# Adding the key bias on VectorE instead of by two one-row matrix products

## What was changed

The two bias products of each tile go. VectorE adds the bias (held on all partitions) as it moves the keys from PSUM to SBUF, ScalarE squares the keys from SBUF after that, and ScalarE's own copy of the keys goes. In VectorE's turn the addition comes first, ahead of the multiplication of the tile two turns back, and the sums of squares move behind the running maxima. The bias must now stay in its buffer, so a quarter of a later weight is loaded over tables that are no longer needed.

```diff
@@ TensorE, keys_1
-                three_passes(PS[0:n_rows, bank, :], tile_of(t, n_rows), (w_hi[:, 0:2 * D], w_lo[:, 0:2 * D]))
-                pe.matmul(PS[0:n_rows, bank, 0:D], ones_r[:, 0:n_rows], b_hi, start=False, stop=True, skip_group_check=True)
-                pe.matmul(PS[0:n_rows, bank, 0:D], ones_r[:, 0:n_rows], b_lo, start=False, stop=True, skip_group_check=True)\
+                three_passes(PS[0:n_rows, bank, :], tile_of(t, n_rows), (w_hi[:, 0:2 * D], w_lo[:, 0:2 * D]))\
                     .then_inc(pe_k1.sem, 1)
@@ ScalarE, key_squares_1
-                wait(act, pe_k1, b * CT + t)
+                wait(act, dve_k1b, b * CT + t)
                 wait(act, dve_k1ss, b * CT + t - 1)
-                act.activation(squared[0:n_rows, :, 0:HD], PS[0:n_rows, bank, 0:D].rearrange("p (h d) -> p h d", h=H),
+                act.activation(squared[0:n_rows, :, 0:HD], centred(t)[0:n_rows, :].rearrange("p (h d) -> p h d", h=H),
                                ACT.Square, scale=HD ** -0.5).then_inc(act_k1s.sem, 1)
-                wait(act, pe_k1T, b * CT + t - 3)
-                act.copy(centred(t)[0:n_rows, :], PS[0:n_rows, bank, 0:D]).then_inc(act_k1c.sem, 1)
                 wait(act, pe_pv, (B + b - 2) * CT + t)
@@ VectorE
+            def biased_keys(b, t):
+                n_rows = rows_in(1, t)
+                wait(dve, pe_k1, b * CT + t)
+                wait(dve, pe_k1T, b * CT + t - 3)
+                dve.tensor_tensor(centred(t)[0:n_rows, :], PS[0:n_rows, t % 2, 0:D], bk_x1[0:n_rows, :], ALU.add)\
+                   .then_inc(dve_k1b.sem, 1)
+
@@ VectorE, normal_keys
                 wait(dve, pool_k1r, b * CT + t)
-                wait(dve, act_k1c, b * CT + t)
+                wait(dve, act_k1s, b * CT + t)
@@ VectorE, one turn
+                    if key and X == 1:
+                        biased_keys(key[0], key[1])
                     if X == 1 and tile_at(first, u, KEY + 2):
                         normal_keys(*tile_at(first, u, KEY + 2)[:2])
-                    if key and X == 1:
-                        key_sums(key[0], key[1])
...
                         if score and score[1] == CT - 1:
                             running_maximum(X, *score)
+                    if key and X == 1:
+                        key_sums(key[0], key[1])
@@ buffers and setup
-        cosT = sb("cosT", [P, R])
-        sinT = sb("sinT", [P, R])
-        causal = sb("causal", [P, S])
+        tables = sb("tables", [P, 2 * R + S])
+        cosT, sinT, causal = tables[:, 0:R], tables[:, R:2 * R], tables[:, 2 * R:2 * R + S]
+        wop_b = tables[:, 0:D]
...
-            act.copy(b_hi, bk_x1[0:1, :]).then_inc(act_whi, 1)
-            act.copy(ones_r, ones[0:1, :]).then_inc(act_whi, 1)
...
-            dve.tensor_tensor(b_lo, bk_x1[0:1, :], b_hi.bitcast(F32), ALU.subtract).then_inc(dve_wlo, 1)
```

More of the change, by code:

```diff
@@ L179, in build @@
         q_hi, q_lo = (sb(n, [P, 2, W], F32R) for n in ("q_hi", "q_lo"))
-        b_hi, b_lo = (w[0:1, 2 * D:3 * D] for w in (w_hi, w_lo))
-        ones_r = w_hi[0:1, 3 * D:3 * D + P]
         keyT = sb("keyT", [P, 3, KC, CR])
@@ L329, in build @@
             .rearrange("p (r d) -> p r d", r=3)
-        wop_x1 = [wop_a[:, 0], wop_a[:, 1], wop_a[:, 2], bk_x1[:, :]]
+        wop_x1 = [wop_a[:, 0], wop_a[:, 1], wop_a[:, 2], wop_b[:, :]]
         mdiag = sb("mdiag", [P, 7, P])
@@ L425, in build @@
         act_yh, pe_vd, dve_vd = sem("act_yh"), sem("pe_vd"), sem("dve_vd")
-        pe_k1, act_k1c, act_k1s, dve_k1ss = step("pe_k1"), step("act_k1c"), step("act_k1s"), step("dve_k1ss")
+        pe_k1, dve_k1b, act_k1s, dve_k1ss = step("pe_k1"), step("dve_k1b"), step("act_k1s"), step("dve_k1ss")
         pool_k1v, pool_k1r, dve_k1n, pe_k1T, act_k1T = (
@@ L521, in _ @@
             sp.dma_start(wop_a, a["wop_x1"][:, 0:3]).then_inc(sp_wop, 16)
-            sp.wait_ge(act_whi, 4)
-            sp.wait_ge(dve_wlo, 2)
+            wait(sp, dve_x, 5 * NT - 1)
             sp.dma_start(wop_x1[3], a["wop_x1"][:, 3]).then_inc(sp_wop, 16)
-            wait(sp, dve_x, 5 * NT - 1)
             sp.dma_start(x_out, x[0:R, :, :].rearrange("p j d -> p (j d)")).then_inc(sp_xs, 16)
@@ L1089, in _ @@
             wait(pe, dve_q1m, NT - 1)
-            pe.wait_ge(dve_wlo, 3)
+            pe.wait_ge(dve_wlo, 2)
             wait(pe, dve_x, 5 * NT - 1)
@@ L1931, in _ @@
                    .then_inc(dve_kd, 1)
-            dve.wait_ge(act_whi, 4)
-            dve.tensor_tensor(b_lo, bk_x1[0:1, :], b_hi.bitcast(F32), ALU.subtract).then_inc(dve_wlo, 1)
+            dve.wait_ge(act_whi, 2)
             dve.tensor_tensor(w_lo[:, D:2 * D], wv_x1, w_hi[:, D:2 * D].bitcast(F32), ALU.subtract)
```

## What the kernel has to compute

```python
kv = jnp.concatenate([y_main @ Wk + bk, y_main @ Wv + bv], axis=-1)
kv = kv.reshape(b, s2, H, 2 * HD)
k = _ln(kv[..., :HD], kn_w, kn_b)      # mean and variance over the 16 numbers of a head
v = kv[..., HD:]
qT = q.transpose(0, 2, 1, 3)
ctx = _attn(qT, k.transpose(0, 2, 1, 3), v.transpose(0, 2, 1, 3))
```

## The kernel as it stood

| | |
|---|---|
| median of 3 runs | 2686.92 us (2686.19 to 2689.51) |
| profiled execution, its own time / span | 2689.84 / 2687.9 us |
| busy share of the span, PE / DVE / ACT / POOL | 92 / 74 / 61 / 66 % |
| 2000 to 2100 us, busy PE / DVE / ACT / POOL | 94.35 / 79.83 / 85.85 / 84.02 us |
| granted TensorE clock there | 1.00 |
| L1743, VectorE's split of three tiles of context, one | 0.54 us |
| L2202, GpSimd's power, one | 3.345 us |

### Profiler output for the unedited kernel

The page is one execution under the profiler, slowest core; times in us unless marked ns, Lnnn a source line. Parts: engine busy times, 40 slices in busy tenths (PEclk is TensorE's granted clock), DMA queues, the critical chain, the costliest instruction groups (busy, mean ns, idle before and its releaser), DMA issues.

```text
span 2687.9 us, 54722 instructions
## 1 busy us (share of the span) xinstructions
PE 2465.0 (92%) x16858; PEld 1707.7 (64%) x16858; DVE 1986.1 (74%) x2978; ACT 1652.3 (61%) x4971; POOL 1785.6 (66%) x979
## 2 busy tenths in 40 slices
PE   6898999999999999999997888699999999999798
PEld 4566767777777777777764666455555555555555
DVE  4355898888888888888889356568787887877554
ACT  3334766667666666666763113278888888888411
POOL 1044788888888888888886212398888888888200
PEclk9699999999999999999999999699999999999899
DMA  4001000000000000000001200100000000000100
GB/s 144 0 32 35 13 24 18 24 24 19 24 19 24 19 24 18 24 24 18 18 10 41 73 8 1 31 21 19 16 19 19 17 19 16 19 19 2 74 4 11
DMA packets 51489, 66.12 MB, mean 25 GB/s; under 512 B 4852, under 2 KB 48312, under 8 KB 49720
## 3 DMA queue, kind: packets, MB, share of 16 engines
q1 hardware_dynamic: 51224, 62.79, 7.8%
HBM read 58.85 MB, written 3.93 MB: 23 GB/s over the span
## 4 chain that ended last, share of the span: by engine, by line
PE 72%; DVE 13%; issue 6%; ACT 6%; POOL 2%; DVEq 1%; DMA 0%; SPq 0%; ACTq 0%; POOLq 0%
PE PS L753 10%; PE PS L680 8%; PE PS L682 8%; PE PS L681 8%; PE PS L790 8%; PE PS L564 5%; PE PS L815 3%; PE PS L1129 3%; PE PS L769 3%; PE PS L744 2%; DVE big L1704 2%; PE PS L880 2%; PE PS L734 2%; DVE ssr L1664 2%; DVE big L1771 2%
## 5 line engine op out<-in xcount | busy, mean ns | idle before, releaser
L2202 POOL TENSOR_TENSOR rkr<-ssr,nhalf 125x16 f32<-125x16 f32 x192 | 640.1, 3345 | 123.6 <-DVE ssr L1755 121.9
L2185 POOL TENSOR_TENSOR rkr<-vek,nhalf 125x16 f32<-125x16 f32 x192 | 597.3, 3111 | 17.9 <-issue 2.0
L680 PE MATMUL PS<-w_hi,c_hi 128*125 128x512 f32 x960 | 491.5, 512 | 13.2 <-ACT c_hi L1312 5.0
L1664 DVE TENSOR_REDUCE ssr<-big 125x4 f32<-125x512 f32 x448 | 297.3, 681 | 175.9 <-ACT big L1264 172.8
L682 PE MATMUL PS<-w_hi,c_lo 128*125 128x512 f32 x960 | 380.8, 397 | 0.0
L681 PE MATMUL PS<-w_lo,c_hi 128*125 128x512 f32 x960 | 380.2, 396 | 0.0
L1270 ACT ACTIVATE xT<-PS 125x128 f32<-125x128 f32 x640 | 181.4, 283 | 250.2 <-PE PS L682 249.1
L1264 ACT ACTIVATE big<-PS 125x512 f32<-125x512 f32 x448 | 273.0, 615 | 95.8 <-DVE ssr L1664 94.5
L753 PE MATMUL PS<-big,keyT 128*125 (+3 forms) x768 | 324.8, 545 | 0.6 <-ACT big L1299 0.6
L1693 DVE TENSOR_TENSOR big<-big 125x896 f32<-125x896 f32 (+1 forms) x264 | 289.5, 1097 | 15.1 <-ACT big L1299 10.3
L1326 ACT ACTIVATE big<-big 125x896 f32<-125x896 f32 (+1 forms) x288 | 275.7, 958 | 17.9 <-DVE big L1771 13.9
(11 more groups left out here) (290 smaller groups left out, 5258.4 us busy)
## 6 DMA issues: line engine op xcount, KB each, us to landing
big<-in_ctxT_dram SPq DMA_DIRECT2D x128, 187.5 KB, 2.4
big<-in_ctx_dram SPq DMA_DIRECT2D x64, 187.5 KB
big<-in_w_dram SPq DMA_DIRECT2D x1, 2560.0 KB, 9.1
big<-in_wq_x_dram SPq DMA_DIRECT2D x1, 2048.0 KB, 8.2
big<-in_wo_x_dram SPq DMA_DIRECT2D x1, 2048.0 KB, 16.9
vo_out<-vo SPq DMA_DIRECT2D x1, 2048.0 KB, 6.3
vo<-vo_out SPq DMA_DIRECT2D x1, 2048.0 KB, 7.7
big<-in_factors_dram SPq DMA_DIRECT2D x1, 2048.0 KB, 8.7
```

The lines of the kernel that those rows point to most:

```text
L680: pe.matmul(out, l_hi, r_hi, start=True, stop=False)
L1664: dve.tensor_reduce(ssr[0:CR, t % 2, 4 * n:4 * n + 4], sqr[0:CR, (sum(SUMS[:t]) + i) % 2, :].rearrange("p (h d) -> p h d", h=4), AX.X, ALU ...
L2185: pool.tensor_tensor(rkr[0:CR, t % 6, :], vek[0:CR, t % 2, :], nhalf[0:CR, 0:H], ALU.pow)\
L2202: pool.tensor_tensor(rkr[0:n_rows, t % 6, :], ssr[0:n_rows, t % 2, :], nhalf[0:n_rows, 0:H], ALU.pow)\
```

## Expected

TensorE was taken to set the pace around the change, with VectorE's addition and multiplication joining its loop. Per batch 1.7 us lost against some 0.6 gained, +1.1 us, 16 times +18 us, setup about 1 us less: 2704 us, 2678 to 2740.

## On the chip

New time over old: 1.034, so slower.

The changed kernel takes 2783.16 us (median of 4 runs, 2772.67 to 2785.1), the kernel before 2688.22 us: the ratio is 1.034 (95% interval 1.0323 to 1.0357), 3.4% slower, some 95 us. The profiled execution took 2772.67 us, with a span of 2770.8 us.

What follows compares the result with a forecast made beforehand.

Steps and rivals of the forecast that it cites:

- The loop: Each ordinary turn: transposes, scores, key passes, then VectorE's addition and multiplication and hand-overs, 3.44 us, weighted values hidden under a wait.
- ordinary turns: Tiles without once-per-batch work: each gains only 0.07 us, some 0.6 us per batch.
- The price of the products: Bias products removed from TensorE: 0.43 us per tile, 192 times, 82 us if nothing else waited.
- GpSimd: GpSimd's work per tile: at 3.3 us it stays just below the pace.
- The clock: TensorE's clock: the prediction has no term for it and prices an undisturbed tile at 3.51 us.
- The once-per-batch turns: VectorE's work besides the ordinary loop delays the next product's consumer: 1.7 us per batch.
- splits: Context splits on VectorE: about 0.2 us on each of two tiles per batch.
- last maximum: The last maximum of a batch on VectorE: about 0.7 us of delay.
- output: The reciprocal and its multiplication on VectorE: about 0.4 us per batch.
- spreading: Maxima and their spreading on VectorE: about 0.2 us per batch.

## Review

### Why the direction was right and the size wrong

The prediction was 2704 us, 2678 to 2740, some 17 us slower than before; measured, the change cost 95 us. Its sum held two terms at nothing, the wait for GpSimd and the fall of the clock, and they were 76 of the 95 us.

**The main cause** is where the addition stands in VectorE's turn: ahead of the multiplication of the keys two turns back. VectorE executes in order, so the multiplication, and with it TensorE's transposes, waits for this turn's product. With the two turned round and nothing else changed, the kernel takes 2668 us instead of 2783 us, against 2687 us before. That order accounts for 115 us, more than the whole loss; the work moved to VectorE does not (VectorE is busy for 88% of the stage in the faster order, 77% in the slower). Part of it came through the two terms below: in the faster order no power of GpSimd took more than 3.11 us, and the mean granted clock in the stage was 0.98 instead of 0.92.

**The loop (right in kind).** The prediction said that transposes, scores, key passes, addition and multiplication would form one loop of 3.44 us and that the weighted values would hide under a wait, so that the 0.43 us of products would be nearly lost. Measured, 3.49 us per ordinary turn against 3.51 before, with a wait of 0.33 us ahead of each pair of transposes. So ordinary turns gained 0.02 us, not 0.07. One reading under it was wrong. The multiplication of the kernel before was said to be finished well ahead, during the scores of the turn before. In the trace the one at 2018.49 us ended at 2018.92, after the scores (2016.21 to 2017.89), and the transposes of the same tile began 0.54 us later; in the next turn the distance was 0.13 us:

```profile
2019.46 0.41 PE L744 MATMUL PS<-ident,big 109*128 109x109 f32 x2
```


**The price of the products (right as a bound, not reached).** The prediction put 82 us on the removed products if nothing else waited. With the products left out of the kernel before and nothing in their place, the kernel took 2645 us, 42 us less.

**GpSimd (wrong, the mechanism was missed).** The prediction said that GpSimd, at 3.3 us per tile, stays just below the pace. It judged a rate and forgot the delay: the change also moved the sums of squares behind the subtraction and the maximum, some 2 us later, and one power per batch takes 5.24 us. VectorE waited 1.56 us for it and TensorE 2.07. With the clock held up by twelve idle transposes in each long wait, that turn took 5.23 us instead of 3.51, 1.7 us per batch or about 27 us in all. With the sums back at the start of the turn the changed kernel took 2728 us: the wait was gone, and one of the falls of the clock with it.

**The clock (wrong, an assumption that was not stated).** Every duration of the sum was one at 2.4 GHz, which held before, when the longest wait of TensorE for VectorE was 1.4 us. After the change three turns of twelve had waits of 1.9 to 2.1 us, and after most of them (27 of 33 from 1850 to 2450 us) the scores and passes that followed ran in part at a granted clock of 0.50, 1.2 GHz, which then took up to twice the time (the first pass 1.31 instead of 0.74 us). The mean in the stage fell from 1.00 to 0.92. Twelve idle transposes laid into each of these waits gave back 36 us, 2747 us instead of 2783, although that kernel had two new stops of TensorE, of open cause, which cost some 11 us. The Trainium skill, "TensorE: Matmul & The Clock Gate", section "HAM oscillation — how this bites in real kernels", describes this for a kernel with a longer wait, for DMA, behind every tile: the array is throttled again and each next tile starts at half rate. This trace agrees in the effect, with 0.50 granted after a wait of 1.86 us; it differs in that the waits here are shorter and 6 of the 33 left the scores at full rate.

**The once-per-batch turns (right in sum, wrong in parts).** The prediction had +1.7 us per batch for splits, last maximum, output and spreading, net of the ordinary turns +1.1 us, or +18 us in all. With the sums at their old place and the clock held up by filling, the measured excess was 1.3 us per batch and 20 us in all (2707 us, where the forecast was 2704). In that kernel the parts came near those forecast too: 0.69 us for the last maximum with the turn ahead of it (0.7 forecast), 0.41 for the output (0.4), 0.25 in one turn with a split (0.2 in each of two), nothing around the spreading (0.2), and the ordinary turns gave back about 0.1 instead of 0.6. With the sums late, as the change was made, and the clock held up they were others: 0.67 for the last maximum, 0.16 for the output, nothing for the splits, 0.57 in the turns around the spreading. That the total came within 3 us of 2704 is partly luck, for a smaller cost and a smaller gain made up for each other.

**The account.** From 2783 us: putting the sums back and filling the two waits that are left with idle transposes comes to 2707 us, 76 us less; the remaining 20 us over the kernel before are the once-per-batch turns. The two removed terms overlap, for each long wait also brings a fall of the clock: the filling alone (of all three waits) gives 36 us, the sums alone 56, both 76. The upper end of the predicted range, 2740 us, had room for less than half of them.

### What to carry to other kernels

Before work is moved onto an in-order engine, look at what stands behind it in that engine's turn: if that needs nothing of this turn, put it first, for here the same instructions in the other order were 4% apart. Price a moved step twice, by its duration and by when its result is now ready, and check the slowest instance of the engine it feeds (5.24 us), not its mean (3.3 us). A sum of waits on TensorE should be looked through for single long ones: here 0.33 us per tile left the clock alone, and about 2 us three times per batch brought it down, which cost at least 36 us more.

### What had not been expected of the hardware

- The clock did not always fall after a long wait. Timeline of TensorE in the changed kernel, two batches on:

```profile
2138.30 0.43 PE L738 MATMUL PS<-ident,big 125*128 125x125 f32 x2 [1.98 <-DVE big L1759]
2138.57 1.67 PE L747 MATMUL PS<-big,keyT 128*125 x4
```

  A wait of 1.98 us here left the scores at 1.67 us, one of 1.86 us in another batch brought them to 2.63. From 1850 to 2450 us, 27 of the 33 waits of 1.75 to 2.09 us were followed by slower scores. With VectorE's order turned round it was 8 of 15 waits of 1.85 to 1.89 us and none of 11 of 1.50 to 1.79; in the kernel before with its bias products left out, 1 of 26 waits of 1.40 to 1.79. Twelve turns in succession of the changed kernel therefore took from 51.6 to 56.1 us.
- The power on GpSimd took 2.90 us in most turns of the changed kernel, 2.90 to 3.55 in the kernel before, and once per batch 5.24 and 4.89; with VectorE's order turned round none took more than 3.11 us. It is not the shape. In the kernel before, the long power is that of the last tile of a batch, which has 109 rows; in the changed kernel that tile takes 2.90 us, and the long one is a tile of 125 rows. The tiles of 109 rows, before and then changed:

```profile
L2202 POOL TENSOR_TENSOR rkr<-ssr,nhalf 109x16 f32<-109x16 f32 x13 | 63.6, 4889 | 6.3 <-DVE ssr L1755 6.3
L2200 POOL TENSOR_TENSOR rkr<-ssr,nhalf 109x16 f32<-109x16 f32 x11 | 31.9, 2896 | 0.0
```

  The Trainium skill, "GPSIMD Engine Reference", section "1. Specifications", says that GpSimd shares its SBUF interfaces with VectorE and meets contention from VectorE's instructions with two SBUF inputs. The traces do not settle whether that is what happens here, since powers of 2.90 us also ran beside such instructions. What makes the one long power stays open, and no run here separates it.
